# Gated cross-attention and MoE block: Tanh, row copies, weight transposes, gathers and additions in other places

### What does this kernel compute?

```python
x = x + tanh(g_xattn) * attention(layernorm(x), ctx_512, Wq, Wkv_expand, Wout)  # causal, softmax per head
h = layernorm(x)
scores = sigmoid(h @ gate_w.T); sc = scores + gate_bias
# two of four groups by the sum of their two best sc, then the four best experts in them
idx, w = top4(sc in those groups); w = 2 * scores[idx] / sum(scores[idx])
moe = sum_k w_k * (silu(h @ w1[e_k]) * (h @ w3[e_k])) @ w2[e_k]
shared = (silu(h @ shared_gate) * (h @ shared_up)) @ shared_down
out = x + tanh(g_ffn) * (moe + shared)
```

### Which lines change?

Tanh moves from the start of ScalarE's list into the first tile of attention. VectorE copies the first two groups of normalised rows before it finishes the second root. The transposes of wout and of the gate weight go ahead of the first scores, with other banks. GpSimd's products for the first routing half wait for three statistics. Of the gathers, 8 instead of 10 go ahead of the sends, and the last two go behind the last send. Each addition of parts comes one pair sooner.

```diff
@@ -266,13 +266,14 @@
         ob_split, onehot_ready, pair_added, acc_done, y_ready = sem("ob_split"), sem("onehot_ready"), sem("pair_added"), sem("acc_done"), sem("y_ready")
 
         HALF = NTOK // 2
-        ADD_AT = [NPAIR - 1, NPAIR, NPAIR + 1, NPAIR + 2]
+        ADD_AT = [NPAIR - 2, NPAIR - 1, NPAIR, NPAIR + 1]
         NWARM = 28
         NWAIT = 1
         NIDENT, NEPS = 2, 3
         NCONST = 25
         NSENT = 9
-        AHEAD = 10
+        AHEAD = 8
+        HELD = 2
         COH_STEP = 2
         PARTS = [(0, 2), (2, 4), (4, 6), (6, NC)]
 
@@ -280,8 +281,8 @@
         PRE = [(("ctx",), "act", 1), (("wkv",), "dve", 0), (("k", 0, 0), "act", 2), (("k", 0, 1), "act", 3),
                (("k", 1, 0), "dve", 4), (("k", 1, 1), "dve", 5), (("wq",), "act", 6), (("h", 0), "dve", 1),
                (("h", 1), "dve", 4), (("v", 0, 0), "act", 7), (("v", 0, 1), "act", 0), (("q", 0, 0), "dve", 5),
-               (("q", 0, 1), "dve", 6), (("v", 1, 0), "dve", 2), (("v", 1, 1), "act", 3), (("h", 2), "act", 4),
-               (("h", 3), "act", 5), (("wout",), "dve", 6), (("gate",), "act", 7), (("q", 1, 0), "dve", 4),
+               (("q", 0, 1), "dve", 6), (("wout",), "dve", 7), (("gate",), "act", 4), (("v", 1, 0), "dve", 2),
+               (("v", 1, 1), "act", 3), (("h", 2), "act", 4), (("h", 3), "act", 5), (("q", 1, 0), "dve", 4),
                (("q", 1, 1), "dve", 5)]
         JOBS = [job for job, _, _ in PRE]
         LATE = JOBS.index(("v", 1, 0))
@@ -477,6 +478,7 @@
                 pool.wait_ge(eoh_ready, n + 1)
                 if n == 0:
                     pool.wait_ge(split_ready, 1)
+                    pool.wait_ge(stats2_ready, 3)
                 for t in range(t0, t1):
                     pool.tensor_tensor(EV[n][:, t - t0], EOH[n][:, t - t0].unsqueeze(2).to_broadcast([P, TOPK, 2, E]),
                                        entry_split[:, t].unsqueeze(3).to_broadcast([P, TOPK, 2, E]), ALU.mult).then_inc(ev_ready, 1)
@@ -507,8 +509,10 @@
                 gather(i)
             for i in range(NSENT):
                 send(i)
-                if AHEAD + i < NPAIR:
+                if AHEAD + i < NPAIR - HELD:
                     gather(AHEAD + i)
+            for i in range(NPAIR - HELD, NPAIR):
+                gather(i)
 
 
         @block.tensor
@@ -941,9 +945,6 @@
                 act.wait_ge(log_ready, n + 1)
                 nc.scalar.activation(rstd[:, t0:t1], rstd[:, t0:t1], ACT.Exp, scale=-0.5).then_inc(guess_ready, 1)
 
-            nc.scalar.preload_act_table_set("exp_and_others")
-            act.wait_ge(g_in, 32)
-            nc.scalar.activation(tg_sb[:, :], g_sb[:, :], ACT.Tanh).then_inc(gates_done, 1)
             nc.scalar.preload_act_table_set("natural_log_exp_and_others")
             act.wait_ge(wkv_in, 16)
             copy(wkv_sb[:, :, 1, :], wkv_sb[:, :, 0, :]).then_inc(wkv_doubled, 1)
@@ -970,7 +971,7 @@
             guess_rstd(1, NT // 2, NT, 2)
             copy_mine(JOBS.index(("wq",)), JOBS.index(("v", 0, 1)))
             normalise_half(1)
-            copy_mine(JOBS.index(("v", 1, 1)), JOBS.index(("h", 3)))
+            copy_mine(JOBS.index(("gate",)), JOBS.index(("h", 3)))
 
             def normalise_x1(n):
 
@@ -1042,7 +1043,11 @@
                 if first:
                     copy_h2T(0, 2)
                 if i == 0:
-                    copy_mine(JOBS.index(("gate",)), LAST)
+                    nc.scalar.preload_act_table_set("exp_and_others")
+                    act.wait_ge(g_in, 32)
+                    nc.scalar.activation(tg_sb[:, :], g_sb[:, :], ACT.Tanh).then_inc(gates_done, 1)
+                if i == 1:
+                    nc.scalar.preload_act_table_set("natural_log_exp_and_others")
                 if first:
                     copy_h2T(0, 3)
                     gate_exp(0)
@@ -1199,9 +1204,9 @@
             copy_mine(JOBS.index(("wkv",)), JOBS.index(("wkv",)))
             finish(first)
             half_statistics(1)
-            copy_mine(JOBS.index(("k", 1, 0)), JOBS.index(("k", 1, 1)))
+            copy_mine(JOBS.index(("k", 1, 0)), JOBS.index(("h", 1)))
             finish(rstd_shift(NT // 2, NT, stats1_ready))
-            copy_mine(JOBS.index(("h", 0)), JOBS.index(("q", 0, 1)))
+            copy_mine(JOBS.index(("q", 0, 0)), JOBS.index(("q", 0, 1)))
 
             def turn(routing):
 
@@ -1354,7 +1359,7 @@
                 if i < NT:
                     softmax_shift(i, routing)
                 if i == 0:
-                    copy_mine(LATE, LAST - 1)
+                    copy_mine(JOBS.index(("wout",)), LAST - 1)
                 if i == 1:
                     copy_mine(LAST, LAST)
                     dve.wait_ge(consts, NCONST)
```

### Where does the old version spend its time?

The page is one execution under the profiler, slowest core; times in us unless marked ns, Lnnn a source line. Parts: engine busy times, 40 slices in busy tenths (PEclk is TensorE's granted clock), DMA queues, the critical chain, the costliest instruction groups (busy, mean ns, idle before and its releaser), DMA issues.

```text
span 165.8 us, 3527 instructions
## 1 busy us (share of the span) xinstructions
PE 139.9 (84%) x1267; PEld 93.1 (56%) x1267; DVE 103.5 (62%) x345; ACT 64.7 (39%) x146; POOL 57.3 (35%) x86
## 2 busy tenths in 40 slices
PE   6826929789999988897988979778999999999960
PEld 6725613645767666586464547454444445776750
DVE  0223871577777898899969999713322136549991
ACT  0315881153443549563157421204444444221200
POOL 7871440044432240000600006277777776000000
PEclk9975896999999999999999999999999999999998
DMA  4999999999999999400025700033432332696006
GB/s 107 174 249 387 386 323 310 312 314 303 305 306 314 315 307 309 125 0 0 6 61 164 220 5 0 3 94 100 104 99 86 104 74 75 201 415 272 2 0 221
DMA packets 36150, 29.64 MB, mean 179 GB/s; under 512 B 4534, under 2 KB 34522, under 8 KB 36134
## 3 DMA queue, kind: packets, MB, share of 16 engines
q1 hardware_dynamic: 32136, 25.37, 52.3%
q0 software_dynamic: 1200, 3.00, 6.7%
q10 hardware_dynamic: 2798, 1.06, 3.3%
HBM read 22.14 MB, written 7.63 MB: 180 GB/s over the span
## 4 chain that ended last, share of the span: by engine, by line
PE 50%; DVE 27%; ACT 7%; DMA 7%; issue 5%; ACTq 2%; DVEq 0%; POOL 0%; POOLq 0%
PE bank L517 41%; PE bank L520 9%; DMA g_sb<-in_g_ffn 5%; DMA slot_room<-token_rows,token 2%; ACT pT_room L931 2%; DVE w_sb L1463 2%; DVE kroom L1341 2%; DVE best L1283 1%; DVE rowmax L1218 1%; DVE score L1277 1%; DVE rs_b L1170 1%; DVE w_sb L1464 1%; DVE probs_room L1225 1%; DVE onehot L1437 1%; DVE qT L1390 1%
## 5 line engine op out<-in xcount | busy, mean ns | idle before, releaser
L461 POOL TENSOR_TENSOR kroom<-kT,rowmask 128x448 f32<-128x448 f32 x16 | 14.6, 933 | 21.3 <-PE bank L517 15.5
L486 POOL DMA_INDIRECT slot_room<-token_rows,token x16 | 16.4, 1024 | 8.7 <-issue 4.3
L1442 DVE TENSOR_TENSOR ctxT_room<-ctxT_room,bank 128x128 f32<-128x128 f32 x16 | 4.6, 288 | 22.3 <-ACT ctxT_room L1098 22.1
L517 PE MATMUL bank<-w_sb,kroom 128*64 128x256 f32 x128 | 17.3, 391 | 0.7 <-ACT kroom L931 0.4
L517 PE MATMUL bank<-ob_hi,onehot 128*128 128x256 f32 x49 | 12.7, 297 | 1.0 <-DVE onehot L1437 1.0
L931 ACT ACTIVATE pT_room<-bank 128x512 f32<-128x512 f32 x16 | 8.7, 593 | 12.4 <-PE bank L520 12.4
L517 PE MATMUL bank<-hT,kT 128*128 128x448 f32 x32 | 12.9, 546 | 0.0
L1218 DVE TENSOR_REDUCE rowmax<-bank 128x8 f32<-128x448 f32 x16 | 9.4, 619 | 4.2 <-PE bank L517 4.2
L517 PE MATMUL bank<-ob_lo,onehot 128*128 128x256 f32 x49 | 12.0, 282 | 0.0
L517 PE MATMUL bank<-hT,kroom 128*128 128x448 f32 x16 | 8.5, 675 | 3.7 <-DVE hT L327 2.9
L481 POOL TENSOR_TENSOR kroom<-eoh,entry_split 128x256 bf16<-128x256 bf16 x8 | 5.2, 675 | 18.3 <-DVE eoh L1307 18.3
(11 more groups left out here) (159 smaller groups left out, 286.8 us busy)
## 6 DMA issues: line engine op xcount, KB each, us to landing
w_sb<-in_L_ffn_w SPq DMA_DIRECT2D x32, 256.0 KB, 5.7
w_sb<-in_L_ffn_w SPq DMA_DIRECT2D x8, 512.0 KB, 6.4
parts<-rows SPq DMA_DIRECT2D x1, 3584.0 KB, 15.7
w_sb<-parts SPq DMA_DIRECT2D x3, 1024.0 KB, 7.0
x_dram<-x_sb SPq DMA_DIRECT2D x4, 224.0 KB
token_rows<-rows SPq DMA_DIRECT2D x4, 224.0 KB
probs_room<-x_dram SPq DMA_DIRECT2D x1, 896.0 KB, 6.8
x_sb<-in_x SPq DMA_DIRECT2D x2, 256.0 KB
```

The costliest lines, as they stand in the source:

```text
L461: pool.tensor_tensor(sbv(kblk[:, t % 2, c, :], "p (b h k) -> p b h k", b=2, h=HPR), src.unsqueeze(2).to_broadcast([P, 2, HPR, S]), rowmask ...
L486: pool.indirect_dma_start(out=gathered[:, i, :], out_offset=None, in_=token_rows, in_offset=bass.IndirectOffsetOnAxis(ap=token[:, i:i + 1] ...
L517: return nc.tensor.matmul(out_, lhsT, rhs, start=start, stop=stop, **kw)
L1442: nc.vector.tensor_tensor(hid[:, i % 2, :], hid[:, i % 2, :], bank[UP_BANK][:, F:2 * F], ALU.mult).then_inc(hid_ready, 1)
```

### How fast was the old version?

| | before |
|---|---|
| median of 3 runs | 166.98 us (165.93 to 168.39) |
| the profiled execution: its own time, its span | 167.56 us, 165.8 us |
| busy: TensorE (PE), VectorE (DVE) | 139.9 us (84%), 103.5 us (62%) |
| busy: ScalarE (ACT), GpSimd (POOL) | 64.7 us (39%), 57.3 us (35%) |
| chain that ended last, by engine | PE 50%, DVE 27%, ACT 7%, DMA 7% |
| the one DMA wait in it above 2% | g_sb<-in_g_ffn, 5% |
| PE busy 14 to 24 us, 24 to 29 us | 7.09 us, 4.94 us |
| granted clock there | 0.82, 0.66 |
| PE busy 106 to 139 us, 139 to 152 us, 152 to 166 us | 31.01, 13.00, 8.17 us |

### Faster or slower?

The edit saved 3.0% of the run time.

| | before | changed |
|---|---|---|
| median | 167.21 us (165.93 to 168.39, 4 runs) | 162.75 us (161.51 to 164.20, 4 runs) |
| ratio to before, 95% interval | | 0.9697 (0.9639 to 0.9755) |
| profiled execution: its own time, span | 167.56 us, 165.8 us | 161.84 us, 160.1 us |
| PE busy, granted clock over the span | 139.9 us, 0.965 | 137.9 us, 0.989 |
| first scores start | 29.96 us | 21.61 us |

Each ratio is taken from runs in the faster of two states, so it leaves out the changed kernel's longest run (164.20 us), one of six runs with the gathers put back and five of ten with the row copies put back, and can differ from the quotient of the medians.

A forecast was written before the change was run, and what follows sets the result against it. It took the head as held by ScalarE's late weight copy, attention by TensorE, the tail by GpSimd's transfers, then VectorE. 3.2 + 2.5 + 0.8 + 1.0 = 7.5 us, from 167.0 to 159.5 us, range 157.0 to 162.5.

The forecast's parts named there:

- Tanh ahead of the weight copy: Head, ScalarE: without Tanh first, the key/value weight copy starts near 9.9 us, 3.4 us sooner, of which 3.2 is kept.
- Row copies ahead of the second root: Head, VectorE: two row copies put before the second root chain follow the key copies directly, ending TensorE's wait 2.5 us sooner.
- The clock behind that gap: Eight matmuls behind TensorE's wait: half a chance of a full clock, worth up to 1.6 us, counted as 0.8.
- The weights' transposes and Tanh inside attention: Transposes fill the 1.0 us wait for query copies; Tanh and table loads fit ScalarE's idle stretches between softmaxes: 0 each.
- The tail, 1.0 us gained: Expert stage: sends end 2.2 us sooner, parts are added a pair earlier; gain 1.3 us, less 0.3 if late.
- The part on the additions: Tail, VectorE: parts added a pair earlier; the last large addition (1.22 and 0.69 us) gives way to the small one (0.68).
- strongest way to miss: Head bound by other loads and early additions stalling VectorE: only 2 us stay, time 165 us; no separate chance given.

### Why the forecast direction held and the size fell short

**The cause.** The changed kernel took 162.75 us against 167.21 (ratio 0.9697, interval 0.9639 to 0.9755). A head that is 8.3 us shorter gives the gain; a tail (from VectorE's first step on gathered rows, its first slot weights, to the end) that is 2.6 us longer takes a third of it back, because the last two gathers were put behind the last send. The read of parts (3,584 KB, 331 to 422 GB/s) starts as soon as that send has landed, and so shares the DMA engines with the last gather. The last gather took 7.4 us to land instead of about 3, and VectorE, which forms the weights of the last three pairs in one step, stood still for 6.5 us. The last gather took 7.3 to 7.9 us in all four kernels in which the read overlapped it. With the gathers' order alone put back the kernel took 158.15 us (ratio 0.9423). The forecast was 159.5 us with a range of 157.0 to 162.5: the median lies 3.25 us above the first and just above the range; the ratio times the 166.98 us that the forecast started from is 161.9. It came this near by two errors that partly cancel: the head gave 8.35 us where 6.5 were forecast, the tail lost 2.6 where 1.0 were to be gained.

**Tanh ahead of the weight copy, 3.2 us.** The order of events was right, and the size: 3.4 us. With Tanh alone put back, the weight copy moved from 9.7 to 13.0 us, the first scores from 21.6 to 25.0, and the kernel took 165.43 us (ratio 0.9893). In part the size is luck: the earlier copy brought the key matmuls forward by 2.8 us, and the other 0.6 us is a term that the forecast did not have, as these matmuls took 1.79 us instead of 2.42 at a higher granted clock.

**Row copies ahead of the second root (1/sqrt of the second half's variances), 2.5 us.** Right, a little small: TensorE's wait of 2.91 us before the queries went completely. With Tanh put back and the row copies early, the first scores started at 24.98 us against 29.96 before; less 1.7 for the clock (next point) and 0.3 for a weight copy that began earlier in that run, 3.0 us are the copies'. With the row copies alone put back the ratio was 0.9928, which is 3.9 us for their place and the clock behind it together; the forecast had 3.3 for the two.

**The clock behind that gap, 0.8 us** (half a chance of 1.6). Mis-sized by giving it half a chance: the full 1.7 us came, 4.94 to 3.25 us for the same eight matmuls, and in the traces of all six kernels with the early row copies they took 3.25 us. With the row copies put back they took 5.85 us behind a wait of 3.54 us, with a granted clock of 0.66 and then 0.50. A wait in front of TensorE work costs its own length and can cost the clock of the work behind it; that is not certain, as one run of the same kernel had a mean granted clock of 0.997 and took 165.01 us. The Trainium skill, in "TensorE: Matmul & The Clock Gate", section "What's actually happening", has the clock set by how busy the array has lately been, with 1.2 and 2.4 GHz as its two levels. The traces agree for the long waits: the work behind waits of 2.9 to 3.7 us ran at a granted clock of 0.50 to 0.66, 0.50 being 1.2 GHz throughout. Behind waits of 2.2 and 2.4 us before the head's first transposes the window from 10 to 14 us had 0.61 in the changed kernel and 1.00 with the old tail, though the two heads are the same, so the traces do not say when a short wait costs the clock.

**The weights' transposes and Tanh inside attention, both 0.** Right. From the first scores to the first slot weights it took 79.9 us before and 80.0 after, with two more table loads of 1.28 us in it. GpSimd's products for the first routing half, which now wait for three statistics, lie in the same stretch; no run takes them alone.

**The tail, 1.0 us gained.** This step failed, at the words that two sends ahead of the last two gathers let the parts land in time: the sum counted what the sends gained by changing places and put at nothing what their new place costs the gathers, and what the read behind the sends would meet. The tail became 2.6 us longer instead. The gain was over-sized too: the sends ended 1.2 us sooner behind the first slot weights, not 2.2, because with eight gathers instead of ten ahead of them GpSimd waits 1.76 us for the first send's data. The part on the additions is borne out by the traces alone: early additions shortened the tail by 0.9 to 1.05 us in two pairs of kernels that differ by nothing else, while the times do not resolve it (ratios 0.9423 with early and 0.9484 with late additions at the old gather order, 0.9697 and 0.9661 with the gathers held; the intervals overlap in both pairs). What the forecast left out is a cost of 3.4 to 3.6 us for the held gathers. Most of it is contention: when SyncE started the read only after the gathers had landed, the gather order unchanged, the last gather landed in 3.3 us instead of 7.9 and the tail was 2.9 us shorter in the traces (1.9 us by the ratios, 0.9550 against 0.9661). The last 0.7 us is probably lateness, which no run isolates: the last gather is issued 30.5 us behind the first slot weights instead of 24.8, and even with the read out of the way TensorE waited 0.64 us for gathered rows there. The Trainium skill says in "DMA: Bandwidth & Descriptors", section "Issuing engines are not separate DMA queues", that DMAs started by ScalarE, SyncE or GpSimd run on the same 16 DMA engines in the end and interleave. The traces agree: the read was issued by SyncE and the gather by GpSimd, and still they met.

**The sum.** Forecast 3.2 + 2.5 + 0.8 + 1.0 = 7.5 us. Measured in the traces: 3.4 + 3.0 + 1.7, with the 0.3 by which the weight copy began earlier in the run with Tanh put back than before the change, make the head's 8.35 us; less 2.6 in the tail that is 5.7 us, the difference of the spans (165.8 and 160.1). The forecast's strongest way to miss named the early additions stalling VectorE; they were not it.

### What carries over to other kernels?

When a change lets a large transfer start earlier, list the small transfers that are still to land at that moment and who waits for them; price them by a run in which they overlap, not by their quiet latency. Either put the small ones first or let the large one wait for them: here its wait of some 3 us for two gathers gave back 2.9 us in the traces, 1.9 by the ratios. In a head that is a chain of short steps, look for the one item in an engine's list that waits for an input nobody needs yet; moving it was worth nearly its whole wait here, and the clock of the TensorE work behind the gap came on top.

### What did the runs show of the hardware?

An indirect gather of 128 rows of 1,056 bytes lands in a median of 3.0 to 3.1 us (the longest 3.3 to 4.5 us in the four kernels in which the read of parts starts behind the last gather), and took 7.3 to 7.9 us beside that read. It holds only 0.135 MB, which at the 420 GB/s of those windows is 0.3 us of transfer, an estimate.

VectorE's shortest operations grew while GpSimd multiplied from SBUF. Timeline of VectorE, changed kernel, the second root beside GpSimd's products of 15.90 to 19.65 us:

```profile
17.11 0.78 DVE L1171 TENSOR_SCALAR rs_a<-mv 128x4 f32<-128x4 f32 x1
17.93 0.85 DVE L1175 SCALAR_TENSOR_TENSOR rs_b<-rstd 128x4 f32<-128x4 f32 x1
18.82 0.86 DVE L1176 TENSOR_TENSOR rs_b<-rs_b,rs_a 128x4 f32<-128x4 f32 x1
19.71 0.16 DVE L1177 SCALAR_TENSOR_TENSOR rstd<-rs_b,rstd 128x4 f32<-128x4 f32 x1
```

Timeline of GpSimd, the later of these products:

```profile
17.83 1.82 POOL L462 TENSOR_TENSOR kroom<-kT,rowmask 128x448 f32<-128x448 f32 x2
```

The same kind of operation on 128x4 elements takes 0.85 us inside that stretch and 0.16 us behind it. The Trainium skill, in "GPSIMD Engine Reference", section "Specifications", has GpSimd's SBUF interfaces shared with VectorE, with contention for VectorE instructions in a 2-port performance mode or with two SBUF inputs. The trace agrees for the operations with two inputs: the last slow one ends at 19.68 us, as GpSimd's last product ends at 19.65. The TENSOR_SCALAR with one input took 0.78 us, and no run shows in which mode it ran. The root that the row copies used to follow runs in this stretch.
